# Four extra ring buffers instead of two, the last values product and the second norm by column halves, and a new table of weight work, in a fused decoder layer on 8 cores

## The chip, the cores and the metric

The kernel runs on the 8 cores of one Trainium2 chip, four to a die, all at once. Cores 2b and 2b+1 share batch element b; each computes 64 of its 128 tokens in the end. The metric is the device time in microseconds of the slowest core, the median of several runs. TensorE (PE) multiplies, VectorE (DVE) and ScalarE (ACT) work elementwise, GpSimd (POOL) makes a few scalars, and SyncE (SP) issues nearly all transfers from one queue, in order.

## The reference

Per batch element, x has 128 tokens of 1024 features. Three blocks, each added to x:

```
x = x + cross_attention(layernorm(x), mask, context, Wq, bq, Wk, bk, Wv, bv)
x = x + lightning_attention(layernorm(x), Wq, Wk, Wv, Wo, rms_w)
x = x + gated_ffn(layernorm(x), w_gate, w_up, w_down, ln_weight)
```

Cross attention has one head over 2048 keys; context rows serve as keys and as values, and the last 128 rows are replaced by the projections of the tokens. The second block has 16 heads of 64, rotary positions and a decay by distance, and an RMS norm ahead of Wo. In the third, activations are rounded to 8 bits per row and each weight matrix (4096 x 1024) to -1, 0 and 1 by its own mean of absolute values:

```
s = 1 / clip(mean(abs(w)), 1e-5);   w = clip(round(w * s), -1, 1) / s
h = silu(qx @ qw_gate) * (qx @ qw_up);   h = rms_norm(h, ln_weight)
y = quant8(h) @ qw_down
```

So nothing of a weight matrix can be rounded until all of it has landed and been summed.

## The kernel before

**Data.** Every core reads all weights and its context, 89.4 MB in all, as transfers of two kinds. A *unit* is 128 x 1024 f32 (512 KB): the cross attention's Wq, Wk, Wv (wx, 24 units, here Q0 to Q7, K0 to K7, V0 to V7), 15 context chunks of 128 rows (ctx, C0 to C14), and the second block's weights in the order k, q, v, o (wl, 32 units). An *FFN tile* is 128 x 2048 f32 (1 MB): 16 each of gate, up and down (wf, f = 0 to 47; here U0 is f = 16, and so on), which have rooms of their own in memory. Units share a ring of 4 KB-per-partition buffers: slots 0 to 7, four more (8 to 11) for the first Wq units, and RK = 2 at 176 and 180 KB, which only k4 and k5 of wl use, once. wl units otherwise go by RL = 4 slots (0 to 3). `ring_slots` (lines 50 to 67) gives each unit the slot of its group that was filled longest ago, and LAST says which unit it replaces: its load waits until TensorE has used that one (`unit_used`).

**Order of loads.** `LOADS` orders the units; GATE_BEFORE, UP_BEFORE and DOWN_BEFORE (lines 86 to 88) say ahead of how many units each FFN tile is issued. SyncE runs through this list (lines 373 to 415) and waits at each for its room: up tiles for ternaries of gate tiles (their rooms come free one by one), the last two up tiles for the last values product (`pv_done`), down tiles for ternaries of up tiles, and so on. One wait holds everything behind it.

**TensorE.** Transposes the normed tokens, projects Wq, and then for four blocks of 512 keys: scores (L997), a quarter of the K or V units (L952), the transposed probabilities (L1004), and for each of four chunks the transposes of the next block's keys (L972) and the values product in two column halves (L1024). Two evacuating copies of every transposed chunk, one by ScalarE (L493) and one by VectorE (L726), must come before the next but one chunk's transposes. Then come the second norm's transposes (L936), the projections k, q (L961, 64 rows), v, the heads, the projection o, the gate and up products (L1167) and the down products (L1201). Between the heads' small steps stand four groups of three products of a tile of ones (`keep_busy`, L946), whose results nobody reads.

**FFN weights.** Each tile is summed (ScalarE L462 with accumulation, VectorE L645), a total and a product with ones give the matrix's mean (L656, L1035, L661), the reciprocal is its scale; then each tile is scaled and rounded to int16 (ScalarE L476, or VectorE L680) and clamped to a ternary in VectorE (L687). Where this stands in the two engines' streams is written in tables: ACT_SUMS, ACT_ROUNDS, DVE_SUMS, DVE_TERNS name a point of the program and up to which tile the sums, roundings or ternaries are brought there (`weights_at(point)`); MEAN_SUM, MEAN_TAKE and MEAN_MATMUL place the mean's steps; ROUNDED_ON_DVE and SUMMED_ON_DVE divide the tiles. TWINS are pairs of down tiles rounded in one instruction of twice the width (L474, L678).

**Hidden values.** The 8-bit rounding of the gated values has four quarters of 512 columns: ScalarE scales two of them to int16 (L617), VectorE the other two (L912), and VectorE clamps all four (L919). TensorE transposes them in two lots of 1024 columns (L1190).

## Time and profile before

| | us |
|---|---|
| median of 3 runs | 317.38 (315.98 to 319.98) |
| the profiled execution | 317.23 |
| its span, core 2, the slowest | 315.4 |
| spans of the eight cores | 305.2 to 315.4 |
| busy: PE, DVE, ACT, POOL (core 2) | 249.2, 163.0, 162.3, 4.5 |
| moved by DMA | 89.83 MB, mean 285 GB/s over the span |

The span runs from the first to the last instruction of a core; the execution's own time has 1.8 us around it. Busy time of TensorE includes matmuls that wait in its pipeline. In a timeline row the first number is the start in us, the second the length of the group (of several instructions that follow each other, from the first's start to the last's end), then engine, line, operation, what it writes and reads, and the count; in square brackets stands how long the engine was idle before it and what ended that. Four matmul records are one unit: two column halves, each in two passes.

### The profile page before, as it was taken

The page shows a single profiled execution, that of the slowest core. Times are in us where ns is not written, and L with a number is a line of the kernel's source. Part 1 is how long each engine was busy: PE and PEld are TensorE (multiplying, and loading weights), DVE is VectorE, ACT ScalarE, POOL GpSimd, SP SyncE. Part 2 cuts the span into 40 slices and gives each one's busy share as a digit, 9 for nine tenths or more (in the row PEclk, how much of TensorE's full clock was granted, in tenths as well). Part 3 has the DMA queues.
Part 4 walks back from the last instruction along what each step waited for, and adds up shares of the span by engine and source line. Part 5 has one row for each costly group of instructions (what it writes and reads, how often), then busy time and mean ns, then how long its engine had stood idle before and what let it go on. Part 6 is the DMA issues. An engine that isn't in the chain of part 4 may idle for free.

```text
span 315.4 us, 2452 instructions; the slowest of 8 cores (305.2 to 315.4 us)
## 1 busy us (share of the span) xinstructions
PE 249.2 (79%) x866; PEld 117.7 (37%) x866; DVE 163.0 (52%) x211; ACT 162.3 (51%) x182; POOL 4.5 (1%) x16
## 2 busy tenths in 40 slices
PE   0699899899899898699995897785998489933093
PEld 0545544554444344354442343132473033512041
DVE  1301314134712379879434985999431060648993
ACT  1101230380217739780101993999229258996993
POOL 0000000000000000000000000000000010000000
PEclk9999988888888888688867688798699675975569
DMA  6999979999999959999999898999789999990001
GB/s 177 320 322 348 329 269 287 330 332 348 343 331 347 337 202 292 309 342 337 325 346 359 302 302 293 320 298 304 269 295 309 332 345 351 340 362 4 0 2 33
DMA packets 18766, 89.83 MB, mean 285 GB/s; under 512 B 2489, under 2 KB 2745, under 8 KB 12610
## 3 DMA queue, kind: packets, MB, share of 16 engines
q1 hardware_dynamic: 17648, 88.74, 83.9%
q10 hardware_dynamic: 1106, 0.93, 1.1%
q8 instruction: 7, 0.11, 0.2%
q14 instruction: 5, 0.04, 0.0%
HBM read 89.41 MB, written 0.26 MB: 284 GB/s over the span
## 4 chain that ended last, share of the span: by engine, by line
PE 48%; DMA 29%; ACT 12%; DVE 6%; issue 2%; SPq 1%; POOL 0%; ACTq 0%; DVEq 0%; POOLq 0%
PE ps L952 19%; DMA ring<-wl 15%; PE ps L997 8%; PE ps L1024 7%; DMA ring<-wx 6%; DMA ring<-ctx 6%; ACT w L476 5%; PE ps L972 4%; PE ps L1167 4%; ACT w L474 3%; PE ps L961 2%; ACT junk L462 2%; DMA x<-x_in 2%; PE ps L936 1%; PE ps L1142 1%
## 5 line engine op out<-in xcount | busy, mean ns | idle before, releaser
L952 PE MATMUL ps<-ring,xT 128*128 128x512 f32 x160 | 86.3, 701 | 7.9 <-DMA ring<-wl 5.2
L462 ACT ACTIVATE junk<-ffn_raw 128x2048 fp8e4<-128x2048 f32 (+1 forms) x35 | 66.1, 1888 | 10.6 <-DMA ffn_raw<-wf 8.8
L952 PEld LDWEIGHTS ps<-ring,xT 128*128 128x128 f32 x160 | 35.2, 224 | 55.6 <-issue 45.2
L476 ACT ACTIVATE w<-ffn_raw,wscale 128x2048 int16<-128x2048 f32 x26 | 49.9, 1994 | 10.2 <-DVE wscale L663 10.2
L687 DVE TENSOR_SCALAR tern<-w 128x2048 fp8e4<-128x2048 int16 (+1 forms) x38 | 42.2, 1140 | 2.3 <-ACT w L476 1.3
L1024 PE MATMUL ps<-ring,pT 128*128 128x512 f32 x60 | 36.5, 748 | 1.5 <-DVE pT L761 1.5
L645 DVE TENSOR_REDUCE absacc<-ffn_raw 128x1 f32<-128x2048 f32 x13 | 29.2, 2279 | 12.8 <-DMA ffn_raw<-wf 12.8
L997 PE MATMUL ps<-keysT,qT 128*128 128x512 f32 x64 | 33.5, 686 | 0.9 <-DVE keysT L726 0.9
L972 PE MATMUL ps<-ident,ring 128*128 128x128 f32 x120 | 18.8, 311 | 6.9 <-ACT keysT L493 3.1
L493 ACT COPY keysT<-ps 128x512 f32<-128x512 f32 x15 | 8.8, 588 | 28.1 <-PE ps L972 28.0
L972 PEld LDWEIGHTS ps<-ident,ring 128*128 128x128 f32 x120 | 16.0, 159 | 14.5 <-issue 8.2
L997 PEld LDWEIGHTS ps<-keysT,qT 128*128 128x128 f32 x64 | 13.8, 217 | 19.3 <-issue 19.3
L726 DVE COPY keysT<-ps 128x512 f32<-128x512 f32 x15 | 10.3, 689 | 19.3 <-PE ps L972 19.3
L522 ACT ACTIVATE sc<-sc,negmax 128x512 f32<-128x512 f32 x4 | 2.9, 720 | 33.7 <-DVE negmax L755 33.7
L1024 PEld LDWEIGHTS ps<-ring,pT 128*128 128x128 f32 x60 | 13.0, 237 | 14.3 <-issue 12.5
L1201 PE MATMUL ps<-tern,hqT 128*64 128x512 bf16 x64 | 10.1, 466 | 10.2 <-DVE hqT L922 8.7
L1167 PE MATMUL ps<-tern,xqT 128*64 128x512 fp8e4 x128 | 16.4, 425 | 0.7 <-ACT xqT L587 0.7
L680 DVE TENSOR_SCALAR w<-ffn_raw,wscale 128x2048 int16<-128x2048 f32 x12 | 15.4, 1281 | 0.0
L936 PE MATMUL ps<-ident,stage 128*128 128x128 f32 x16 | 3.9, 426 | 12.1 <-DVE stage L708 12.1
L961 PE MATMUL ps<-ring,oT 128*64 128x512 f32 x32 | 9.3, 719 | 5.2 <-DMA ring<-wl 5.2
L961 PE MATMUL ps<-ring,xT 128*64 128x512 f32 x32 | 10.1, 762 | 2.8 <-DMA ring<-wl 2.7
L474 ACT ACTIVATE w<-ffn_raw,wscale 128x4096 int16<-128x4096 f32 x3 | 11.0, 3702 | 2.1 <-DVE wscale L663 2.1
(148 smaller groups left out, 177.9 us busy)
## 6 DMA issues: line engine op xcount, KB each, us to landing
ffn_raw<-wf SPq DMA_DIRECT2D x48, 1024.0 KB, 15.0
ring<-wl SPq DMA_DIRECT2D x32, 512.0 KB, 6.8
ring<-wx SPq DMA_DIRECT2D x24, 512.0 KB, 14.2
ring<-ctx SPq DMA_DIRECT2D x15, 512.0 KB, 8.9
x<-x_in SPq DMA_DIRECT2D x1, 512.0 KB, 5.8
sc<-mask SPq DMA_DIRECT2D x2, 256.0 KB, 12.0
sc<-mask ACTq DMA_DIRECT2D x2, 256.0 KB, 8.7
rot<-rot_in ACTq DMA_DIRECT2D x1, 128.0 KB, 8.0
```

Source lines behind the costliest of these rows:

```text
L462: nc.scalar.activation(junk[:, cols], raw[f][:, cols], ACT.Abs, accum_out=absacc[:, f:f + 1], saturate=False).then_inc(abs_act, 1)
L474: nc.scalar.activation(w162[r], raw2[r][:].rearrange("p (h c) -> p h c", h=4), ACT.Copy, scale=wscale[:, m:m + 1]).then_inc(round_act, 1)
L476: nc.scalar.activation(w16[r], raw[r].rearrange("p (h c) -> p h c", h=2), ACT.Copy, scale=wscale[:, m:m + 1]).then_inc(round_act, 1)
L645: nc.vector.tensor_reduce(absacc[:, f:f + 1], raw[f], AX.X, ALU.add, apply_absolute_value=True).then_inc(abs_dve, 1)
L680: link(nc.vector.tensor_scalar(w16[r], raw[r].rearrange("p (h c) -> p h c", h=2), scale, 1.0, ALU.mult, ALU.min))
L687: nc.vector.tensor_scalar(tern[r][:, :, :], w16[r], -1.0, 1.0, ALU.max, ALU.min, **clamp).then_inc(ternary, 1)
L952: ins = nc.tensor.matmul(ps[:, b + h, :], lhs[:, c, :], ring[SLOT[units[c]]][:, 512 * h:512 * h + 512], start=(c == 0), stop=(stop and c = ...
L961: ins = nc.tensor.matmul(ps[OWN * h:OWN * h + OWN, b, :], lhs[:, c, 0:OWN], ring[SLOT[units[c]]][:, 512 * h:512 * h + 512], start=(c == 0) ...
L972: ins = nc.tensor.transpose(ps[:, b + c // 4, (c % 4) * P:(c % 4 + 1) * P], src[:, c * P:(c + 1) * P], ident[:])
L997: ins = nc.tensor.matmul(ps[:, 6, :], qT[:, c, :], keysT[:, c, :], start=(c == 0), stop=(c == EB - 1))
L1024: ins = nc.tensor.matmul(ps[:, 2 + h, :], pT[:, c, :], values[:, 512 * h:512 * h + 512], start=(c == 0), stop=(c == BT - 1))
L1167: ins = nc.tensor.matmul(ps[OWN * t:OWN * t + OWN, b, :], xqT[:, c, :], tern[f][:, c % 2, 512 * t:512 * t + 512], start=(c == 0), stop=(c ...
```

## The change

1. **Ring.** RK = 4: two more slots, at 160 KB (where x lies until the second norm) and 172 KB (the normed tokens). k4 to k7 of wl take these four; q units may use slots 0 to 3, 12 and 14; v and o stay as they were. The load of k6 waits for the second norm's transposes (`tx_done` 4); that of k5 for both halves of the last values product. The decays of the heads, which are written at 160 KB, wait for the last q unit's use.
2. **Last block.** Its values product runs over the first 512 columns of all four chunks and then over the second 512, each with a signal of its own; VectorE adds each half to x and takes its statistics at once, and normalises in two instructions, after each of which TensorE may transpose four blocks.
3. **Gated values.** VectorE alone scales and clamps them, in two lots of 1024 columns; ScalarE does none.
4. **No ones products.** `keep_busy` and its four calls go.
5. **Tables.** All tables of loads, sums, roundings, ternaries and means have new numbers.

The diff, without the longer of the tables:

```diff
-R, RL, RX, RK = 8, 4, 4, 2
+R, RL, RX, RK = 8, 4, 4, 4
...
-        elif ULK + RL <= k < ULK + RL + RK:
+        elif ULK + RL <= k < ULQ:
             own = range(R + RX, R + RX + RK)
+        elif k < ULQ:
+            own = range(RL)
+        elif k < ULV:
+            own = [*range(RL), R + RX, R + RX + 2]
...
-ACT_ROUNDS = {'scores2': 2, 'keys20': 12, 'keys23': 16, 'own': 35}
+ACT_ROUNDS = {'exp2': 11, 'keys22': 12, 'keys23': 16, 'own': 32, 'tokens': 36}
...
-DVE_TERNS = {'max2': 3, 'keys20': 6, 'keys21': 9, 'scores3': 16, 'krot': 32, 'hqb': 36}
-MEAN_SUM = {'hqb': 2, 'tokens': 1, 'max2': 0}
+DVE_TERNS = {'max2': 6, 'keys22': 8, 'scores3': 16, 'tokens': 18, 'krot': 32}
+MEAN_SUM = {'hqb': 2, 'tokens': 1, 'merged1': 0}
...
-ROUNDED_ON_DVE = ((0, 2, 5, 7, 10, 11, 14), (0, 4, 11), (0, 1, 2, 3, 7, 12, 14))
-SUMMED_ON_DVE = ((1, 5, 7, 8, 15), (1, 3, 5, 8, 10, 11, 15), (14,))
+ROUNDED_ON_DVE = ((0, 2, 7, 10, 11, 14), (0, 1, 6, 8), (0, 2, 3, 6, 10))
+SUMMED_ON_DVE = ((0, 2, 7, 8, 9, 11, 14), (1, 3, 8, 11, 15), (15,))
...
-        ring += [at(f"ring{R + RX + s}", 176 + 4 * s, [P, 1024], F32) for s in range(RK)]
+        ring += [at(f"ring{R + RX + s}", (176, 180, 160, 172)[s], [P, 1024], F32) for s in range(RK)]
...
-                        sp.wait_ge(pv_done, 1)
+                        sp.wait_ge(pv_done, 2)
+                    if n == ULK + RL + 2:
+                        sp.wait_ge(tx_done, 4)
...
             act.wait_ge(dist_landed, 16)
+            act.wait_ge(unit_used, ULV)
...
-            for m in (0, 2):
-                cols = slice(512 * m, 512 * m + 512)
-                act.wait_ge(hscale_done, 1)
-                nc.scalar.activation(hq16[:, cols], hw[:, cols], ACT.Copy, scale=hsc[:]).then_inc(hq16_act, 1)
...
-            dve.wait_ge(pv_done, 1)
             for h in range(2):
                 cols = slice(512 * h, 512 * h + 512)
+                dve.wait_ge(pv_done, h + 1)
                 nc.vector.scalar_tensor_tensor(x[:, cols], ps[:, 2 + h, :], rinv[:, 0:1], x[:, cols],
                                                ALU.mult, ALU.add).then_inc(x_added, 1)
-            dve.wait_ge(x_added, 2)
-            layer_stats(x)
-            normalise(stage[:], x[:], 1).then_inc(normed, 1)
+                dve.wait_ge(x_added, h + 1)
+                ins = nc.vector.bn_stats(stats[:, h, :], x[:, cols])
+            link(ins)
+            nc.vector.bn_aggr(mv[:], stats[:].rearrange("p h s -> p (h s)")).then_inc(var_ready, 1)
+            for h in range(2):
+                cols = slice(512 * h, 512 * h + 512)
+                normalise(stage[:, cols], x[:, cols], 1).then_inc(normed, 1)
...
-            for m in (1, 3):
-                cols = slice(512 * m, 512 * m + 512)
+            for m in range(2):
+                cols = slice(1024 * m, 1024 * m + 1024)
                 nc.vector.tensor_scalar(hq16[:, cols], hw[:, cols], hsc[:], 127.0, ALU.mult, ALU.min).then_inc(hq16_dve, 1)
...
+                for h, c in (itertools.product(range(2), range(BT)) if b == KB - 1 else ()):
...
-            keep_busy(5, 3)
...
-            keep_busy(4, 3)
```

**Where it moves instructions.** SyncE's queue from U12 (the first row before; k4 is the first row after) to the first q units; `ring12` to `ring15` are the RK slots, `ffn_raw28` to `ffn_raw31` the up tiles U12 to U15. Before:

```order
L412 DMA ffn_raw28_92<-wf 128x2048
L412 DMA ffn_raw29_93<-wf 128x2048
L385 DMA ring2_180<-wl 128x1024
L385 DMA ring12_190<-wl 128x1024
L385 DMA ring13_191<-wl 128x1024
L385 DMA ring3_181<-wl 128x1024
L412 DMA ffn_raw30_94<-wf 128x2048
L412 DMA ffn_raw31_95<-wf 128x2048
L385 DMA ring0_178<-wl 128x1024
L385 DMA ring1_179<-wl 128x1024
L385 DMA ring2_180<-wl 128x1024
L385 DMA ring3_181<-wl 128x1024
```

After:

```order
L392 DMA ring12_190<-wl 128x1024
L419 DMA ffn_raw28_92<-wf 128x2048
L419 DMA ffn_raw29_93<-wf 128x2048
L419 DMA ffn_raw30_94<-wf 128x2048
L392 DMA ring13_191<-wl 128x1024
L419 DMA ffn_raw31_95<-wf 128x2048
L392 DMA ring14_192<-wl 128x1024
L392 DMA ring15_193<-wl 128x1024
L392 DMA ring3_181<-wl 128x1024
L392 DMA ring0_178<-wl 128x1024
L392 DMA ring1_179<-wl 128x1024
L392 DMA ring2_180<-wl 128x1024
```

The loads of k6 and k7, which stood behind one another's used slots 3 and 0 with the two last up tiles between them, go to slots 14 and 15; the last two up tiles stand on either side of k5, and the q units begin at slot 3 instead of 1.

ScalarE around the third exponential (the row that writes `sc` and `rsum`); `w16_n` is the rounded gate tile n, `keysT` the copy of a chunk of transposed keys. Before:

```order
L462 ACTIVATE junk_201,absacc_240<-ffn_raw14_78 128x2048
L476 ACTIVATE w16_1_103<-ffn_raw1_65,wscale_243 128x2x1024
L522 ACTIVATE sc_203,rsum_236<-sc_203,negmax_235 128x512
L526 ACTIVATE alpha_237<-kmax_234,negmax_235 128x1
L493 COPY keysT_192<-ps 128x4x128
L476 ACTIVATE w16_3_105<-ffn_raw3_67,wscale_243 128x2x1024
L476 ACTIVATE w16_4_106<-ffn_raw4_68,wscale_243 128x2x1024
L476 ACTIVATE w16_6_108<-ffn_raw6_70,wscale_243 128x2x1024
L476 ACTIVATE w16_8_110<-ffn_raw8_72,wscale_243 128x2x1024
L476 ACTIVATE w16_9_111<-ffn_raw9_73,wscale_243 128x2x1024
L493 COPY keysT_192<-ps 128x4x128 x2
```

After:

```order
L469 ACTIVATE junk_203,absacc_242<-ffn_raw15_79 128x2048
L529 ACTIVATE sc_205,rsum_238<-sc_205,negmax_237 128x512
L533 ACTIVATE alpha_239<-kmax_236,negmax_237 128x1
L483 ACTIVATE w16_1_103<-ffn_raw1_65,wscale_245 128x2x1024
L483 ACTIVATE w16_3_105<-ffn_raw3_67,wscale_245 128x2x1024
L483 ACTIVATE w16_4_106<-ffn_raw4_68,wscale_245 128x2x1024
L483 ACTIVATE w16_5_107<-ffn_raw5_69,wscale_245 128x2x1024
L483 ACTIVATE w16_6_108<-ffn_raw6_70,wscale_245 128x2x1024
L483 ACTIVATE w16_8_110<-ffn_raw8_72,wscale_245 128x2x1024
L483 ACTIVATE w16_9_111<-ffn_raw9_73,wscale_245 128x2x1024
L500 COPY keysT_194<-ps 128x4x128 x2
L469 ACTIVATE junk_203,absacc_242<-ffn_raw16_80 128x2048
```

Seven roundings, tile 5 now among them, stand between the exponential and the first key copy; before it was one ahead of the exponential and five behind the first copy.

VectorE from the rounding of the gated values (`hq16`) to the first ternary of the down matrix; `absacc` takes the sums. Before:

```order
L912 TENSOR_SCALAR hq16_221<-hw_215,scalars_249 128x512 x2
L919 TENSOR_SCALAR hqb_222<-hq16_221 128x512 x4
L645 TENSOR_REDUCE absacc_240<-ffn_raw45_53 128x1
L641 TENSOR_REDUCE absacc_240<-ffn_raw47_101 128x1
L656 TENSOR_REDUCE tot_241<-absacc_240 128x1
L661 TENSOR_SCALAR wmean_242<-ps 128x1
L663 RECIPROCAL wscale_243<-wmean_242 128x1
L678 TENSOR_SCALAR w16_32_54<-ffn_raw32_49,wscale_243 128x4x1024
```

After:

```order
L920 TENSOR_SCALAR hq16_223<-hw_217,scalars_251 128x1024
L922 TENSOR_SCALAR hqb_224<-hq16_223 128x1024
L920 TENSOR_SCALAR hq16_223<-hw_217,scalars_251 128x1024
L922 TENSOR_SCALAR hqb_224<-hq16_223 128x1024
L645 TENSOR_REDUCE absacc_242<-ffn_raw47_101 128x1
L660 TENSOR_REDUCE tot_243<-absacc_242 128x1
L665 TENSOR_SCALAR wmean_244<-ps 128x1
L667 RECIPROCAL wscale_245<-wmean_244 128x1
L925 COPY hqT_225<-ps 128x1024
L928 TENSOR_SCALAR scalars_251<-amax_246,wmean_244 128x1
L682 TENSOR_SCALAR w16_32_54<-ffn_raw32_49,wscale_245 128x4x1024
```

A whole tile's sum has left VectorE, and the copy of the transposed hidden values (`hqT`) now stands ahead of the first down roundings; before it stood behind three tiles' worth of them.

## Rows read from the trace of the kernel before

**Rows 1.** The view by cores: span and mean granted clock.

```profile
core 2: 315.4 us, clock 0.809
...
core 4: 305.2 us, clock 0.903
```

**Rows 2.** The page, rate of the transfers in 40 equal slices of the span.

```profile
GB/s 177 320 322 348 329 269 287 330 332 348 343 331 347 337 202 292 309 342 337 325 346 359 302 302 293 320 298 304 269 295 309 332 345 351 340 362 4 0 2 33
```

**Rows 3.** Busy time by windows, core 2: PE, PEld, DVE, ACT, POOL, granted clock, DMA share, rate.

```profile
47.00:62.00 15.00, 13.03 (x47) 7.36 (x46) 4.87 (x5) 2.73 (x4) 0.00 (x0) 0.81 0.99 307
110.00:150.00 40.00, 34.35 (x91) 17.09 (x92) 34.02 (x36) 22.79 (x21) 0.00 (x0) 0.79 0.90 297
150.00:180.00 30.00, 25.55 (x53) 10.85 (x52) 16.41 (x24) 8.24 (x12) 0.75 (x2) 0.71 0.99 344
180.00:232.00 52.00, 43.73 (x123) 17.56 (x123) 39.75 (x37) 38.52 (x42) 0.00 (x0) 0.84 0.89 290
232.00:250.00 18.00, 12.08 (x105) 6.80 (x104) 2.64 (x8) 9.82 (x15) 0.74 (x2) 0.90 0.99 312
250.00:284.00 34.00, 27.25 (x154) 11.71 (x150) 13.94 (x32) 25.61 (x33) 1.78 (x4) 0.75 0.98 350
```

**Rows 4.** The same windows view of core 4.

```profile
110.00:150.00 40.00, 33.38 (x97) 15.80 (x95) 34.26 (x38) 23.38 (x23) 0.00 (x0) 0.92 0.91 306
180.00:232.00 52.00, 40.11 (x193) 18.89 (x193) 35.09 (x42) 35.47 (x46) 0.74 (x2) 0.97 0.94 320
```

**Rows 5.** Timeline of SyncE's queue, core 2: start us, length from first issue to last, count.

```profile
154.56 24.19 SPq L385 DMA_DIRECT2D ring<-wl  x4
...
180.52 27.77 SPq L385 DMA_DIRECT2D ring<-wl  x13
```

**Rows 6.** Timeline of core 2 at the second norm.

```profile
167.12 1.41 DVE L795 SCALAR_TENSOR_TENSOR x<-ps,rinv,x 128x512 f32<-128x512 f32 x2 [6.37 <-PE ps L1024]
168.57 1.29 DVE L702 BATCH_NORM_STATS2 stats<-x 128x6 f32<-128x512 f32 x2
...
171.06 0.81 DVE L708 TENSOR_SCALAR stage<-x,mv,rstd 128x1024 f32<-128x1024 f32 x1 [0.96 <-POOL rstd L441]
171.92 1.97 PE L936 MATMUL ps<-ident,stage 128*128 128x128 f32 x8 [2.05 <-DVE stage L708]
```

**Rows 7.** Timeline of core 2 at the third block of keys.

```profile
114.00 2.00 ACT L476 ACTIVATE w<-ffn_raw,wscale 128x2048 int16<-128x2048 f32 x1 [4.95 <-DVE wscale L663]
...
119.47 9.58 ACT L476 ACTIVATE w<-ffn_raw,wscale 128x2048 int16<-128x2048 f32 x5
...
123.21 1.23 PE L972 MATMUL ps<-ident,ring 128*128 128x128 f32 x8
...
129.63 1.49 PE L972 MATMUL ps<-ident,ring 128*128 128x128 f32 x8 [3.09 <-ACT keysT L493]
```

**Rows 8.** Timeline of core 2 from the last hidden products to the down mean.

```profile
283.19 1.91 ACT L462 ACTIVATE junk<-ffn_raw 128x2048 fp8e4<-128x2048 f32 x1
...
284.49 0.88 DVE L912 TENSOR_SCALAR hq<-hw,scalars 128x512 int16<-128x512 f32 x2
...
285.10 1.32 ACT L617 ACTIVATE hq<-hw,scalars 128x512 int16<-128x512 f32 x2
285.84 1.11 DVE L919 TENSOR_SCALAR hqb<-hq 128x512 bf16<-128x512 int16 x4 [0.46 <-ACT hq L617]
...
286.86 2.28 DVE L645 TENSOR_REDUCE absacc<-ffn_raw 128x1 f32<-128x2048 f32 x1
...
290.38 0.17 DVE L656 TENSOR_REDUCE tot<-absacc 128x1 f32<-128x17 f32 x1
```

**Rows 9.** Timeline of TensorE, core 2, at the v products and behind them.

```profile
209.26 7.13 PE L952 MATMUL ps<-ring,xT 128*128 128x512 f32 x16 [0.31 <-DMA ring<-wl]
219.73 10.20 PE L952 MATMUL ps<-ring,xT 128*128 128x512 f32 x16 [3.33 <-DMA ring<-wl]
...
231.24 2.00 PE L1105 MATMUL ps<-lqT,lkT 64*128 64x64 f32 x32 [0.21 <-ACT lqT L559]
```

More of the change, by code:

```diff
@@ L1 @@
+import itertools
 import math
@@ L423, in _ @@
         def _(pool):
-            nc.gpsimd.memset(ones[:], 1.0).then_inc(ones_made, 1)
+            nc.gpsimd.memset(ones[:], 1.0).then_inc(consts_made, 1)
             nc.gpsimd.memset(mhalf[:], -0.5).then_inc(pchain, 1)
@@ L909, in _ @@
             dve.wait_ge(hscale_done, 1)
-            for m in (1, 3):
-                cols = slice(512 * m, 512 * m + 512)
+            for m in range(2):
+                cols = slice(1024 * m, 1024 * m + 1024)
                 nc.vector.tensor_scalar(hq16[:, cols], hw[:, cols], hsc[:], 127.0, ALU.mult, ALU.min).then_inc(hq16_dve, 1)
-            for m in range(4):
-                cols = slice(512 * m, 512 * m + 512)
-                if m % 2 == 0:
-                    dve.wait_ge(hq16_act, m // 2 + 1)
-                else:
-                    dve.wait_ge(hq16_dve, m // 2 + 1)
+                dve.wait_ge(hq16_dve, m + 1)
                 nc.vector.tensor_scalar(hqb[:, cols], hq16[:, cols], -128.0, 127.0, ALU.max, ALU.min).then_inc(hq_done, 1)
@@ L941, in transpose_tokens @@
                 pe.wait_ge(xT_dve, n + 1)
-            def keep_busy(b, n):
-                for _ in range(n):
-                    nc.tensor.matmul(ps[:, b, 0:P], ones[:], ones[:], start=True, stop=True)
             def project(units, b, chunks, lhs, stop=True):
@@ L1010, in block_values @@
                     ins.then_inc(v_done, 1)
-                for c in range(BT):
+                for h, c in (itertools.product(range(2), range(BT)) if b == KB - 1 else ()):
+                    t = BT * b + c
+                    if c == 0 and not h:
+                        pe.wait_ge(pT_ready, b + 1)
+                        pe.wait_ge(merged, b)
+                    if t == VT:
+                        pe.wait_ge(vnew_done, h + 1)
+                    ins = nc.tensor.matmul(ps[:, 2 + h, :], pT[:, c, :], (ring[SLOT[UC[t]]] if t < VT else vnew)[:, 512 * h:512 * h + 512],
+                                           start=(c == 0), stop=(c == BT - 1))
+                    if c == BT - 1:
+                        ins.then_inc(pv_done, 1)
+                    elif h:
+                        ins.then_inc(unit_used, 1)
+                    if h:
+                        mean_at(f"values{b}{c}")
+                for c in (range(BT) if b < KB - 1 else ()):
                     t = BT * b + c
@@ L1019, in block_values @@
                             pe.wait_ge(merged, b)
-                    if t == VT:
-                        pe.wait_ge(vnew_done, 2)
-                    values = ring[SLOT[UC[t]]] if t < VT else vnew
                     for h in range(2):
-                        ins = nc.tensor.matmul(ps[:, 2 + h, :], pT[:, c, :], values[:, 512 * h:512 * h + 512],
+                        ins = nc.tensor.matmul(ps[:, 2 + h, :], pT[:, c, :], ring[SLOT[UC[t]]][:, 512 * h:512 * h + 512],
                                                start=(c == 0), stop=(c == BT - 1))
-                    if t < VT:
-                        ins.then_inc(unit_used, 1)
+                    ins.then_inc(unit_used, 1)
                     mean_at(f"values{b}{c}")
-                if b == KB - 1:
-                    ins.then_inc(pv_done, 1)
             def mean_weight(m):
@@ L1153, in _ @@
             spread(3)
-            pe.wait_ge(consts_made, 1)
+            pe.wait_ge(consts_made, 2)
             pe.wait_ge(xq_done, 1)
```

26 lines of the change are left out of this document (12 added, 14 removed).

## The prediction

> **What bounds the kernel now.** I began with the cores. The eight spans lie between 305.2 and 315.4 us; core 2, the slowest, is the one profiled, and core 4 is the fastest [rows 1]. In the page's forty slices of 7.9 us the DMA rate stands between 269 and 362 GB/s in all but one from the second to the 36th, and from the 37th on nothing lands [rows 2]. So there are two parts: a stream of transfers, and a tail in which nothing lands. The last transfers bring the down weights, whose mean must be known before any of them can be rounded, so the tail is of fixed work and starts where the stream ends.
>
> The windows say how good the stream is. At 150:180 it runs at 344 GB/s, at 250:284 at 350 [rows 3]; I take 345 as full. Missing time is then length times (1 - rate/345): in 47:62, 15 x 38/345 = 1.7 us; in 110:150, 40 x 48/345 = 5.6; in 180:232, 52 x 55/345 = 8.3; in 232:250, 18 x 33/345 = 1.7. Together 17.3 us in which the engines had too little queued. Core 4 misses 4.5 and 3.8 us in the second and third of these [rows 4]. That is most of what sets it apart from core 2. TensorE is busy in these stretches too, but 8.3 of 52 us it is not [rows 3]: it and the stream wait for each other through the ring.
>
> **The two ring buffers.** SyncE's queue shows the mechanism [rows 5]: four wl loads issued at 154.56 take 24.19 us, the last of them held until the first k unit is used, until 154.56 + 24.19 = 178.75, and the U loads behind it wait as long though their own condition (the last values product, behind which VectorE adds at 167.12 [rows 6]) had long come. After 180.52 thirteen ring loads take 27.77 us, each waiting for a use: 13 x 0.524 MB / 27.77 us = 245 GB/s. Afterwards the loads of k6 and k7 go to the new slots and wait only for the second norm's transposes, over at about 171.9 + 2.0 = 173.9; the two U loads pass at about 167; k6 is issued 4.5 us sooner, k7 about 6, and q0 is no longer behind a used k unit at the fourth place but the sixth. Backlog at 180 is then about 3 us instead of none, and in the q part it is six deep. The v units have four slots as before, so something stays open there: of 8.3 us I take 7.2 as recovered (bounds: 0, if v sets the pace throughout, and 8.3).
>
> **The new order of loads.** One gate load now stands ahead of the context chunk that waits for a used k unit, and fills the hole at 47:62: 1.2 of 1.7 us (0 to 1.7). Between 110 and 150 the U loads are released one by one by finished ternaries, and this remains; what moves is that the gate mean is ready sooner (its last sum stands on ScalarE ahead of the third exponential, and its product is behind v1's, whose load comes sooner by the 1.2 us) and the first U loads go ahead of a V load. 1.5 of 5.6 us (bounds -6.0, worked out under the second rival, and 5.6). In 232:250 a down load stands among the o loads sooner: 0.9 of 1.7 (0 to 1.7). Sum of the stream: 7.2 + 1.2 + 1.5 + 0.9 = 10.8 us.
>
> **The roundings placed anew.** ScalarE now makes seven roundings between the third exponential and the first key copy; before it made one ahead of the exponential and five after the first copy, 9.58 us [rows 7], behind which TensorE waited 3.09 us until 129.63 for a copy. Seven cost 7 x 1.92 = 13.4 us. The scale was there at 114.00; if it comes 2.4 us sooner, they run from 111.6 to 125.0, and the second chunk's transposes can follow a copy of 0.6 later, at 125.6, where they were at 123.21. From the second to the third lie 129.63 - 123.21 - 3.09 = 3.3 us without the wait, so the third's come at 128.9 instead of 129.63. VectorE makes six ternaries instead of three ahead of the copy of the probabilities, each after its rounding; the sixth rounded by ScalarE's fourth, at 119.3, ends near 120.5, and TensorE waits for that copy as it did before. So this costs TensorE about as much as it gives, 2.4 at one chunk and -0.7 at the next. I take nothing, since the stream had 180 filled by then with its own backlog.
>
> **Second norm by halves.** Before, 1.41 us of adding and 1.29 of statistics follow the last product, then 0.81 of normalising [rows 6]. By halves, with the first half of each beside products or transposes, 0.71 + 0.65 + 0.33 = 1.7 us go. They end on TensorE's k products, and the loads behind these are the 7.2 us already taken, so nothing is added (if TensorE paces the k part after all, 1.7 more).
>
> **The tail.** Before: VectorE and ScalarE quantise (0.88, 1.32 and 1.11 us), VectorE then sums one whole matrix (2.28) and half of the last (some 1.2), and the total stands at 290.38 [rows 8]. After: VectorE quantises alone, in instructions of 1024 columns, which the trace does not show. Each lies between one and two of 512, so the four cost between 1.44 and 2.87 us; I take 2.5, near the upper end, as waits stand between. From 284.49 that is 287.0, and the half sum makes 288.2. ScalarE, free of its 1.32, sums the whole matrix from 285.1 to 287.0 (1.91 like the one before it) and its half to 288.1, with the reading of each sum to 288.4. The total is at 288.5: 1.9 us gained (1.5 to 2.3 with the bounds). The roundings after it keep their weight: on ScalarE a pair costs two singles, and four pairs and two singles replace three and four, ten matrices each. Nothing there.
>
> **The ones products.** They go at four places. Behind the first the products wait 0.21 us more for a copy of ScalarE [rows 9]: it lay under a wait, as the others do beside steps of VectorE and ScalarE as short. Cost and gain 0; what they may do to the clock is a rival.
>
> **Sum.** 10.8 + 1.9 = 12.7 us. The profiled execution took 317.23 us for its span of 315.4, hardly other than the median, 317.38. 317.2 - 12.7 = 304.5 us. Core 4's 305.2 with holes of its own supports it: the change takes from the slow cores what core 4 never lost. A difference below 2% of 317.4, 6.3 us, is about what a measurement of this kernel can't tell from none.
>
> **Rivals.**
> The holes move (0.20). TensorE paces v and o, whose slots are not more; half of the 8.3 us returns there, and 232:250 and 110:150 give nothing: 317.2 - 1.9 - 1.2 - 3.6 = 310.5 us. For it: 84% of 180:232 is TensorE busy [rows 3]. Against: core 4 reaches 320 GB/s there with the old ring [rows 4].
> The middle gives it back (0.13). If the gate scale comes no sooner than before, at 114.0, and the exponential stays ahead of the roundings (1 us), the first key copy ends at 114.0 + 1.0 + 13.4 + 0.6 = 129.0 and the third chunk's transposes come at 132.3, 2.7 us later than 129.63; the ternaries that release the fifth and sixth U loads now stand a chunk later, another 3.3 us, and the 1.5 us are not there: 304.5 + 7.5 = 312 us. For it: the 3.09 us stall already there [rows 7]. Against: backlog in 150:180 was full, which hides part.
> The clock falls (0.05), the one that ends slower. Sixteen products of v took 7.13 us at a granted clock of 1.00 and 10.20 where it was partly 0.50 [rows 9], that is the 1.2 GHz level; a v unit (four of them) is 1.8 us at full clock and double at half. If TensorE stays at the lower level from q to o, 8 x 1.8 for v and 16 x 0.9 for q and o make 28.6 us: 333 us. It cancels the gain from 45% of that stretch on, and is over 2% slower from about two thirds. The place is the chain from the last v product to the first of o, where the removed products stood and where TensorE now idles between small steps. Against: before, the granted clock was 0.90 in 232:250 and 0.84 in 180:232, longer without such products [rows 3]. The Trainium skill, in TensorE: Matmul & The Clock Gate, section on HAM oscillation, says that gaps in which the array idles send it back to the lower clock, and so that more gaps here make what follows slower; by that rule alone the eight o units would pay up to 7.2 us, and the sum would be 311.7 us.
>
> **How the numbers follow.** Forecast 0.62, rivals 0.20, 0.13, 0.05. Predicted 304.5 us. Low: all bounds of the stream at their good ends add 1.1 + 0.5 + 0.8 and about 3 of the 110:150 stretch, and the norm's 1.7 less overlap: 298. High: it reaches past both middle rivals, 313. Faster by over 2% (below 311.0): the forecast's nearly whole share, most of the first rival, a little of the second: 0.80. Within 2%: 0.15. Slower: 0.05.
>
> **What would show it.** 180:232 at 330 GB/s or more, no stop of SyncE near 154 to 178, the k6 load issued near 174 or before; the total of the down mean at 276 to 279 us; the tail from there to the end as long as now. It is wrong if the stream still ends near 284, if TensorE's wait for key copies exceeds 6 us, or if the granted clock in 200:250 lies near 0.5.

## The result, and the profile after

The changed kernel takes 313.77 us (median of 4 executions, 312.74 to 314.50) against 318.68 for the kernel before in the same comparison: ratio 0.987, 95% interval 0.983 to 0.992. Forecast were 304.5 us. The 318.68 counts an execution of 321.99 us that fell in a slower state, and the ratio leaves it out (mean of the other three 317.78). So the change gains some 4 to 5 us where 12.7 were forecast: clear of none, and under 2%. On another chip (run e5 below) the ratio was 0.990 (0.986 to 0.993).

The view by cores of the changed kernel; its execution took 313.88 us, and core 6 is the one profiled:

```profile
core 0: 308.4 us, clock 0.886
core 1: 310.4 us, clock 0.866
core 2: 308.2 us, clock 0.875
core 3: 305.8 us, clock 0.892
core 4: 306.4 us, clock 0.883
core 5: 310.0 us, clock 0.892
core 6: 312.1 us, clock 0.876
core 7: 308.5 us, clock 0.881
```

Core 2 went from 315.4 [rows 1] to 308.2, 7.2 of the 12.7 us. But core 4 went from 305.2 to 306.4, and core 6, 307.3 before, is now the slowest. The mean of the eight fell from 310.2 to 308.7 only. More than half of what was predicted came on that core; the time is set by another.

Busy time by windows, the changed kernel, core 2 (columns as in rows 3):

```profile
47.00:62.00 15.00, 13.77 (x53) 7.19 (x51) 3.10 (x6) 6.36 (x9) 0.00 (x0) 1.00 0.98 286
110.00:150.00 40.00, 31.41 (x94) 15.49 (x95) 32.97 (x37) 31.57 (x30) 0.00 (x0) 0.91 0.91 295
180.00:232.00 52.00, 39.63 (x142) 16.35 (x142) 34.55 (x36) 31.59 (x37) 0.00 (x0) 0.93 1.00 326
```

The same view of core 6:

```profile
47.00:62.00 15.00, 11.51 (x52) 6.68 (x53) 2.77 (x4) 5.76 (x8) 0.00 (x0) 1.00 1.01 341
110.00:150.00 40.00, 31.35 (x94) 15.60 (x95) 32.78 (x37) 31.48 (x30) 0.00 (x0) 0.91 0.92 287
180.00:232.00 52.00, 38.26 (x109) 14.86 (x108) 33.27 (x35) 31.77 (x37) 0.00 (x0) 0.90 0.97 313
232.00:250.00 18.00, 15.28 (x100) 7.80 (x97) 3.16 (x9) 9.93 (x15) 0.74 (x2) 0.72 0.98 315
```

From 180 to 232 us core 2 moves 326 GB/s where it moved 290 [rows 3], but from 110 to 150 it moves 295 and core 6 287: that hole is as deep as it was. SyncE's queue, core 2 (start us, from first issue to last, count):

```profile
154.13 14.31 SPq L419 DMA_DIRECT2D ffn_raw<-wf  x3
168.49 0.62 SPq L392 DMA_DIRECT2D ring<-wl  x1
169.16 0.49 SPq L419 DMA_DIRECT2D ffn_raw<-wf  x1
172.55 31.56 SPq L392 DMA_DIRECT2D ring<-wl  x13
```

The stop of 24.19 us [rows 5] is now one of 14.31 (for the last values product), and the k6 load goes out at 172.5: the mechanism is as predicted. But what it buys is seen at TensorE, core 6:

```profile
186.24 2.93 PE L951 MATMUL ps<-ring,xT 128*128 128x512 f32 x4 [2.22 <-DMA ring<-wl]
190.77 3.55 PE L951 MATMUL ps<-ring,xT 128*128 128x512 f32 x4 [1.60 <-DMA ring<-wl]
```

It still waits for k units. They are issued earlier and land when they did: on core 2 the k7 load landed at 192.5 before (12.0 us after its issue) and lands at 191.1 now (18.2 us after it); the mean of the eight cores is 190.3 before and 191.1 now. A load issued earlier into a full stream only waits longer.

The end of the chain of waits of the changed kernel, core 6 (start us, us, what), is ScalarE's from 271.84 us, where the view begins, but for one step of VectorE (0.76 us at 278.18); below its last pieces stand timeline rows of ScalarE and VectorE from the first silu on:

```profile
283.96 2.01 ACT junk L469 x2
...
286.06 1.16 ACT junk L469 x2
...
287.24 0.18 DVE tot L660
```

```profile
263.98 0.69 ACT L606 ACTIVATE hid<-ps,scalars 128x512 f32<-128x512 f32 x1
264.56 1.90 ACT L469 ACTIVATE junk<-ffn_raw 128x2048 fp8e4<-128x2048 f32 x1
266.65 1.91 ACT L469 ACTIVATE junk<-ffn_raw 128x2048 fp8e4<-128x2048 f32 x1
268.74 1.91 ACT L469 ACTIVATE junk<-ffn_raw 128x2048 fp8e4<-128x2048 f32 x1
270.65 0.67 ACT L606 ACTIVATE hid<-ps,scalars 128x512 f32<-128x512 f32 x1
...
271.42 0.75 DVE L894 SCALAR_TENSOR_TENSOR hid<-ps,scalars,hid 128x512 f32<-128x512 f32 x1 [4.43 <-ACT hid L606]
...
283.18 0.75 DVE L920 TENSOR_SCALAR hq<-hw,scalars 128x1024 int16<-128x1024 f32 x1
283.97 0.43 DVE L922 TENSOR_SCALAR hqb<-hq 128x1024 bf16<-128x1024 int16 x1
284.31 0.75 DVE L920 TENSOR_SCALAR hq<-hw,scalars 128x1024 int16<-128x1024 f32 x1
285.10 0.43 DVE L922 TENSOR_SCALAR hqb<-hq 128x1024 bf16<-128x1024 int16 x1
285.44 1.21 DVE L645 TENSOR_REDUCE absacc<-ffn_raw 128x1 f32<-128x1024 f32 x1
287.24 0.17 DVE L660 TENSOR_REDUCE tot<-absacc 128x1 f32<-128x17 f32 x1 [0.59 <-ACT junk L469]
```

The quantisation on VectorE takes 2.4 us (2.5 forecast), since the wide instructions take 0.75 and 0.43 each; shared by both engines it took 2.5 (from 284.49 to 286.95 [rows 8]), so by itself it gains 0.1. VectorE is done at 286.6 and waits 0.59 for ScalarE, whose last three whole sums and half sum follow each other with hardly a gap. From the first silu to the total core 2 took 290.38 - 267.20 = 23.2 us before, and core 6 takes 287.24 - 263.98 = 23.3 now: the 1.9 us of the tail are not there.

### The profile page after: what moved, and what is told of

Read it like the earlier page. It is cut to its first block and busy times, and to the rows that moved or that the text cites. A ratio compares the mean times of both kernels' runs of the same rounds, so it can differ in the third digit from the quotient of the medians.

```text
span 312.1 us, 2405 instructions; the slowest of 8 cores (305.8 to 312.1 us)
## 1 busy us (share of the span) xinstructions
PE 231.4 (74%) x842; PEld 107.7 (35%) x842; DVE 161.7 (52%) x210; ACT 162.6 (52%) x181; POOL 4.4 (1%) x16
## 5 line engine op out<-in xcount | busy, mean ns | idle before, releaser
L951 PE MATMUL ps<-ring,xT 128*128 128x512 f32 x160 | 80.5, 654 | 18.3 <-DMA ring<-wl 10.3
L951 PEld LDWEIGHTS ps<-ring,xT 128*128 128x128 f32 x160 | 32.0, 207 | 61.6 <-issue 35.4
L483 ACT ACTIVATE w<-ffn_raw,wscale 128x2048 int16<-128x2048 f32 x24 | 45.9, 1991 | 8.4 <-DVE wscale L667 8.4
L1035 PE MATMUL ps<-ring,pT 128*128 128x512 f32 x48 | 26.2, 674 | 6.2 <-DVE pT L765 6.2
L996 PE MATMUL ps<-keysT,qT 128*128 128x512 f32 x64 | 28.4, 596 | 2.4 <-issue 1.1
L684 DVE TENSOR_SCALAR w<-ffn_raw,wscale 128x2048 int16<-128x2048 f32 x14 | 17.9, 1282 | 0.1
L481 ACT ACTIVATE w<-ffn_raw,wscale 128x4096 int16<-128x4096 f32 x4 | 14.6, 3698 | 0.4 <-DVE wscale L667 0.4
L1035 PEld LDWEIGHTS ps<-ring,pT 128*128 128x128 f32 x48 | 9.2, 214 | 13.3 <-issue 6.8
L894 DVE SCALAR_TENSOR_TENSOR hid<-ps,scalars,hid 128x512 f32<-128x512 f32 x4 | 3.0, 749 | 15.8 <-ACT hid L606 15.8
L1171 PEld LDWEIGHTS ps<-tern,xqT 128*64 128x64 bf16 x128 | 7.4, 118 | 9.4 <-issue 1.7
```

What stands on the lines that cost most here:

```text
L481: nc.scalar.activation(w162[r], raw2[r][:].rearrange("p (h c) -> p h c", h=4), ACT.Copy, scale=wscale[:, m:m + 1]).then_inc(round_act, 1)
L483: nc.scalar.activation(w16[r], raw[r].rearrange("p (h c) -> p h c", h=2), ACT.Copy, scale=wscale[:, m:m + 1]).then_inc(round_act, 1)
L684: link(nc.vector.tensor_scalar(w16[r], raw[r].rearrange("p (h c) -> p h c", h=2), scale, 1.0, ALU.mult, ALU.min))
L951: ins = nc.tensor.matmul(ps[:, b + h, :], lhs[:, c, :], ring[SLOT[units[c]]][:, 512 * h:512 * h + 512], start=(c == 0), stop=(stop and c = ...
L996: ins = nc.tensor.matmul(ps[:, 6, :], qT[:, c, :], keysT[:, c, :], start=(c == 0), stop=(c == EB - 1))
L1035: ins = nc.tensor.matmul(ps[:, 2 + h, :], pT[:, c, :], ring[SLOT[UC[t]]][:, 512 * h:512 * h + 512], start=(c == 0), stop=(c == BT - 1))
```

## The experiments

Two measures beside the medians. **Mean span**: of the eight cores, over the executions of a kernel, always beside that of the kernel before on the same chip. **Lag**: the bytes landed by a time t on all eight cores together, and how much sooner the transfers-only kernel e1 had landed as many. The lag grows in a hole and hardly shrinks where the stream is full. Since e1 ran on one chip, once, a row's growth from one time to the next says more than its level. Lag, last landing and total are of the one profiled execution (means of cores):

```
                        lag at (us)                  last    total   median   ratio to
                        110   150   180   230        landing (down)  us       before
before                  1.0   4.5   4.8   9.1        281.3   285.1   318.68
changed                 0.9   5.5   5.9   7.5        280.4   283.8   313.77   0.987
e5  changed again       0.5   5.3   5.4   6.2        278.6   282.7   312.99   0.990
e3  ring alone          2.2   6.2   6.5   8.1        280.6   284.0   316.00   0.986
e4  without ring        0.6   5.3   5.6   9.8        282.7   286.3   319.55   0.998
e6  old places          1.0   4.0   3.9   5.4        277.2   280.7   312.03   0.989
e7  whole norm          0.2   4.4   4.4   5.7        278.3   281.7   313.26   0.988
e12 ones back           0.4   5.1   5.6   6.4        278.9   282.7   313.02   0.981
e11 quantise on both    0.8   5.7   6.1   7.7        279.9   286.6   315.99   0.990
e2  two sums moved      0.6   5.5   5.7   6.8        279.7   281.2   310.64   0.973
e9  e2 again            1.1   5.3   5.6   7.2        279.7   281.5   311.97   0.980
e15 e2 again            1.0   4.8   5.3   6.5        279.5   280.9   311.77   0.978
e8  e2, late up loads  -0.1   4.3   4.2   7.5        279.6   282.4   313.12   0.990
e10 e2, old places      3.7   6.8   7.1   8.2        281.0   282.4   315.05   0.987
e13 e10, new gate       0.7   5.5   5.7   7.2        279.2   280.9   311.83   0.976
e14 e2, old up loads    0.8   7.5   8.2  10.0        282.9   284.5   314.02   0.984
```

e1 to e4 ran on one chip, e5 to e8 on a second (where the kernel before was faster: mean span 310.0 against 312.6 to 312.7 on the others), e9 to e12 on a third, e13 to e15 on a fourth; the chip of the first two rows is not on record. Across chips ratios and mean spans say more than medians.

**e1, the transfers alone.** SyncE's block as changed, with a wait for the landing of what stood in the buffer in place of every wait for its use; all other engines' blocks and the output's computation are left out.

> This kernel leaves the whole computation out: only SyncE's transfers of the changed kernel are left (x, 71 ring units of 0.52 MB, 48 feed-forward units of 1.05 MB, 88.1 MB a core), in the changed kernel's order, each waiting only for the landing of what stood in its place. Theory S (the prediction's: a core's queue runs at 345 GB/s whenever it holds transfers, so that all that is missing are holes): every core ends at 6 + 88.1/0.345 = 261 us, all within 2 us of each other, and the changed kernel's last landing at 283 us has 22 us of holes in it. Rival P (the rate is shared by several cores, so that a hole of one core is filled by another): no core holds 345 while all run; the sum of the eight cores lies near the 2,600 to 2,650 GB/s that the changed kernel shows from 200 to 250 us, the median end is 88.1/0.328 + 6 = 275 us, the cores end some 5 to 10 us apart, and less than 10 us of the changed kernel's time is left to gain in the stream.

Measured: 275.93 us, spans 270.1 to 274.2. Its windows on core 2:

```profile
110.00:150.00 40.00, 0.00 (x0) 1.00 1.00 328
150.00:180.00 30.00, 0.00 (x0) 1.00 0.99 341
180.00:232.00 52.00, 0.00 (x0) 1.00 1.00 336
```

Mean of the eight cores in the five windows of the prediction: 340, 334, 341, 332, 334 GB/s. So 345 is not what a core gets, least in 180:232. With nothing computed the last transfer lands at 272.3 us on the mean of the cores, 8.1 before the changed kernel's 280.4 and not 22: rival P, though its rate (328) was too low and the cores end 4 us apart, not 5 to 10. Where a core gets more, its neighbour gets less, as two cores of the kernel before show, core 6 first and then core 7:

```profile
272.00:274.00 2.00, 0.00 (x0) 0.01 (x1) 1.77 (x5) 1.70 (x3) 0.00 (x0) 1.00 0.99 332
278.00:280.00 2.00, 1.69 (x16) 1.62 (x16) 1.88 (x5) 0.95 (x2) 0.00 (x0) 0.50 0.06 25
280.00:282.00 2.00, 0.20 (x2) 0.00 (x0) 2.00 (x2) 1.45 (x3) 0.00 (x0) 0.50 0.00 0
```

```profile
272.00:274.00 2.00, 2.00 (x22) 1.03 (x20) 1.81 (x3) 1.22 (x4) 0.00 (x0) 1.00 1.02 356
278.00:280.00 2.00, 0.03 (x2) 0.00 (x0) 0.83 (x2) 1.73 (x6) 0.00 (x0) 1.00 1.04 438
280.00:282.00 2.00, 0.27 (x2) 0.30 (x2) 1.51 (x4) 1.91 (x3) 0.00 (x0) 0.68 0.98 414
```

While both have transfers they move 332 and 356 GB/s; when core 6 has all but landed its last, core 7 goes at 438 and 414. In 45 executions of the kernel before on these chips the spans of two cores of a pair (0 and 1, 2 and 3, ...), each less the mean of its execution, correlate with -0.55 to -0.73, those of cores of different pairs with -0.06 on the mean (as they stand, -0.29 to -0.63 and 0.09); a core differs from the mean of its execution by 3.5 us (standard deviation), the mean of a pair by 1.4; and each of the eight was the slowest at least twice. The Trainium skill, HBM Reference, Specifications (TRN2), says that the two cores of a memory domain share its bandwidth and that a core alone gets more than its share; the rows above agree (438 beside 25). Its share of 358 GB/s a core is more than the 332 to 341 measured here with all eight going; the measurement decides.

**e2, two sums off ScalarE.**

```diff
-SUMMED_ON_DVE = (..., (15,))
+SUMMED_ON_DVE = (..., (9, 11, 15))
+DVE_SUMS: 'hidden0': 42, 'hidden2': 44
```

> The changed kernel with two of ScalarE's sums of the down projection (units 9 and 11) on VectorE, after the first and the third gated block. Theory A (from the first silu on ScalarE is the row that sets the total: 7 sums of 2.1 us, 4 silus, 4 squares, the half sum): ScalarE is 4.2 us shorter, and the total then follows the last landing; it comes 1.5 to 2.5 us earlier than in the changed kernel (mean over the cores 283.8, so 281.5 to 282.3) and the time is 311.5. Rival B (the last landing sets the total, whatever ScalarE does): the total moves by less than 0.5 us and the time stays at 313.8. Rival C (VectorE's sums, 2.3 us each, come in between the gated blocks, delay the multiplications and so ScalarE's squares): the total comes 1 us later, 314.8.

Measured: 310.64 us, total at 281.2. Theory A. On its core 7:

```profile
264.70 1.91 ACT L469 ACTIVATE junk<-ffn_raw 128x2048 fp8e4<-128x2048 f32 x1
266.62 0.67 ACT L606 ACTIVATE hid<-ps,scalars 128x512 f32<-128x512 f32 x1
...
280.22 1.91 ACT L469 ACTIVATE junk<-ffn_raw 128x2048 fp8e4<-128x2048 f32 x1 [0.36 <-DMA ffn_raw<-wf]
282.64 1.06 ACT L469 ACTIVATE junk<-ffn_raw 128x1024 fp8e4<-128x1024 f32 x1 [0.42 <-DMA ffn_raw<-wf]
...
283.96 0.17 DVE L660 TENSOR_REDUCE tot<-absacc 128x1 f32<-128x17 f32 x1
```

ScalarE now waits for the transfers at its last sums, and the total is 1.5 us behind the last landing on the mean, where it was 3.4 in the changed kernel and 3.8 before (1.8 and 1.4 in e9 and e15, the same kernel). That is 1.9 us less than in the changed kernel, the amount that the prediction had expected of the tail, but by other means.

**e3 and e4, the ring.** e3 is the kernel before with the changed ring_slots(), the four addresses, the wait for tx_done 4 and that of the decays for ULV. e4 is the changed kernel with these taken back.

> The kernel before with the two more ring buffers and their waits alone (its own orders of loads, sums and roundings; second norm, tail and ones products as before). Theory S (holes of one core's queue are worth their length; the prediction counted 7.2 us for this part): the last landing comes 5 to 7 us earlier on every core and the time is 311 to 313. Rival P (cores share what rate there is): 0 to 2 us earlier, time 316.5 to 318.5.

> The changed kernel with its ring of k loads cut back to the two buffers of the kernel before (all else as changed). Theory S: 5 to 7 us slower than the changed kernel, 319 to 321, and the rate from 180 to 230 us falls back to some 290 GB/s on the slowest core. Rival P: 0.5 to 2 us slower, 314.5 to 316, since the other cores take up the rate that one leaves.

Measured: e3 316.00, ratio 0.986 (0.982 to 0.991), mean span 308.6 against 312.6: 4.0 us. e4 319.55, ratio 0.998 (0.994 to 1.002), mean span 312.2. e3 lies between the theories' numbers, nearer to P's. e4's median lies in theory S's (319 to 321), but set against the kernel before on its own chip it is 2.5 to 3.5 us behind the changed kernel (0.998 against 0.990 and 0.987), again between them; its slowest core moves 301 GB/s from 180 to 230 us. From 180 to 230 us the lag grows by 4.3 and 4.2 us without the buffers (before, e4) and by 1.6, 1.6 and 0.8 with them (e3, changed, e5): 2.9 us. By ratios the ring is worth 2.5 to 4.4 us, which is about all that the change gains: without it the changed kernel is as fast as the kernel before.

**e5 to e7, the places and the norm.** e6 has the kernel before's tables (GATE_BEFORE to SUMMED_ON_DVE) under the changed code; e7 has the last values product and the second norm whole.

> The changed kernel itself, on the same chip as the next three, so that they can be set against it. All theories: 313 to 315.

> The changed kernel with the kernel before's numbers for the loads of gate, up and down, for the sums, the roundings, the ternaries and the means (nothing placed anew), and with its ring, halves, quantisation on VectorE and no ones products. The prediction gave the new places 3.6 us (gate ahead of the fifteenth context unit 1.2, up loads 1.5, 232 to 250 us 0.9). Theory S: 3 to 4 us slower than the changed kernel, 317 to 318. Rival P (the stream is at what the cores share for most of the time, so the places only move holes): within 1 us of the changed kernel, 313 to 315. Rival Q (the new places cost something: ScalarE's two more sums ahead of the total, and the up loads that stand ahead of the k loads): 1 to 2.5 us faster, 311.3 to 312.8.

> The changed kernel with the last values product and the second norm whole, as in the kernel before. The prediction counted the halves at nothing, since the transfers behind them are behind a full queue (1.7 us shorter chain, hidden). Theory N: within 0.7 us of the changed kernel. Rival M (the k loads wait for buffers that are freed by the k product, so an earlier start of it frees them earlier): 1 to 1.7 us slower, and the last k load lands that much later (191.1 to 192.5).

Measured: 312.99, 312.03 and 313.26; mean spans 307.5, 306.4 and 307.4 (before 310.0). The norm by halves is worth nothing, as predicted (Theory N). The new places gained nothing on this chip, and rather lost 1 us (rival Q), though the intervals of e5 and e6 overlap. e6 also shows the changed quantisation under the old sums: the total is 3.5 us behind the last landing, as before, with VectorE's whole sum (2.28 us) and half sum still behind the quantisation.

**e8, up units 14 and 15 behind the last k unit**, on e2: the last two of UP_BEFORE 47, 47 and not 44, 45.

> The kernel with two sums on VectorE (the second run) with the last two up units (14 and 15) loaded behind the last k unit and not ahead of k5 and k6. Theory K (the k product waits for k6 and k7, 2.2 and 1.6 us, because 2 x 3.1 us of up loads stand ahead): k7 lands 5 to 6 us earlier, q, v and o loads are freed earlier, the last down unit lands 1 to 2 us earlier, and the time is 309 to 309.8. Rival S (the bytes are the same and the queue was full, so the end doesn't move): 310.2 to 311. Rival L (the up units' total then comes later and the up ternaries, which free the rooms of the down units, with it): 311.5 to 313.

Measured: 313.12, ratio 0.990 against 0.973 to 0.980 of e2: slower by 1.2 to 2.5 us by the medians, by 3 to 5 by the ratios. k7 lands at 183.4 and not 190.7, and the q loads behind it no sooner (204.2 for the last, 203.9 in e2); the up total comes at 191.8 and not 190.0. Rival L's number, and the up total comes later as it says. The bytes are the same, and the loads behind k7 gain nothing. The rest of its path was not followed: the last landing is where it was in e2, but the total is 2.8 us behind it and not 1.4 to 1.8.

**e9 to e12.** e10 is e2's tail under the kernel before's tables; e11 the changed kernel with the kernel before's four-part quantisation; e12 with its ones products.

> The second run's kernel once more (two sums of the down projection on VectorE), to be set against the next three on the same chip and against the changed kernel through the mean span of the eight cores. Theory A: 0.973 to 0.98 of the kernel before, some 2.5 us under the changed kernel (ratio 0.987 to 0.990). Rival: the 3.1 us of the second run came from that chip, and it is within 1 us of the changed kernel, ratio 0.987 to 0.990.

> The two best parts together: the kernel before's places and numbers (sixth run) with down units 9 and 11 summed on VectorE and the half sum of the last unit ahead of the transposed copy. Theory (the two gains add: 1.2 us in the stream by the mean span of the cores, 2.5 us at the total): 1 to 1.5 us under the run before this one, ratio to the kernel before 0.965 to 0.975, 308 to 310. Rival (the total then waits for the last landing in both, and the landing is set by the cores' shared rate): as the run before this one.

> The changed kernel with the gated values quantised on both engines in four parts, as in the kernel before, and all sums where the changed kernel has them. Theory A (ScalarE sets the total and its last sum stands ahead of its two parts of the quantisation): the total comes when it came (within 0.5 us) and the time is that of the changed kernel. Prediction's view (the parts on VectorE save 1.9 us ahead of the total): 1.5 to 2 us slower than the changed kernel.

> The changed kernel with the kernel before's four groups of three ones products on TensorE. Theory (they run while TensorE waits, and cost and give nothing): within 0.7 us of the changed kernel, granted clock as in the changed kernel. Rival (they keep the clock up where the o and gate products follow): 1 us faster. Other rival (they delay the products behind them by 12 x 0.2 us): 1 us slower.

Measured: 311.97, 315.05, 315.99, 313.02. e9 holds; its interval, 0.974 to 0.985, is just below e5's and e11's, but overlaps the changed kernel's first one (0.983 to 0.992). The ones products show no effect beyond the noise: 0.981 (0.975 to 0.987) against the changed kernel's 0.987 and 0.990 on other chips, mean granted clock 0.853 (0.848 in e9). A gain of 1 us from having them, as the rival said, is not excluded, as the changed kernel itself did not run on this chip. e10 failed: the two gains did not add, it is 3.1 us slower than e9 (1.0 by the mean span). Its lag at 110 us is 3.7 where all kernels with the new gate places have 1.1 or less, and its rate from 47 to 62 us is 288 GB/s on the mean of the cores (316 in e9). e11 failed as well, and shows what my theory had left out, here on its core 7:

```profile
285.40 1.06 ACT L469 ACTIVATE junk<-ffn_raw 128x1024 fp8e4<-128x1024 f32 x1
...
286.45 1.32 ACT L625 ACTIVATE hq<-hw,scalars 128x512 int16<-128x512 f32 x2
```

```profile
287.19 1.11 DVE L931 TENSOR_SCALAR hqb<-hq 128x512 bf16<-128x512 int16 x4 [3.79 <-ACT hq L625]
```

With the half sum of the last unit ahead of them (the changed place, 'squared3': 48), ScalarE's two parts come behind the last landing, and VectorE waits 3.79 us for them. The total is 6.7 us behind the last landing instead of 3.4 to 4.2, and the time is 3.0 us over e12's on the same chip. So the quantisation on VectorE is worth some 3 us in the changed order; it pays for what that order puts on ScalarE (two more whole sums, 4.2 us, and the half sum ahead of the quantisation), and nothing is left over.

**e13 to e15, which places.** e13 is e10 with the changed GATE_BEFORE, e14 is e2 with the old UP_BEFORE, e15 e2 once more.

> The tenth run's kernel (the kernel before's places and numbers, tail sums on VectorE) with the changed kernel's places for the gate loads alone. Lag is meant as the time by which the bytes landed on all eight cores together are behind the transfers-only kernel. Theory G (the gate places close the hole at 40 to 60 us, and the rest of the new places loses 1 us from 110 to 150): lag 0.5 to 1.1 us at 110 us and not 3.7, 4 to 4.5 at 150 us and not 5 to 5.5, total at 279.5 on the mean and the time 1 to 2 us under e15. Rival V (the differences at 110 us are from chip to chip, not of the places): lag 2 or more at 110 us, time as e15 or up to 3 us over it.

> The second run's kernel (changed kernel with two sums of the down projection on VectorE) with the kernel before's places for the up loads alone. Theory U (the first up load, which waits for a ternary, stands ahead of V4 and keeps it back): the growth of the lag from 110 to 150 us falls from 4.6 to 3.5 us and the time is 1 us under e15. Rival T (the growth comes from when the ternaries are made, that is from the places of roundings and the mean): growth 4.4 to 5 us, time as e15 within 0.7.

> The second run's kernel, as the reference of the two above on the same chip: 0.973 to 0.98 of the kernel before; lag 0.5 to 1.1 us at 110 us, growth to 150 us 4.3 to 4.9 us.

Measured: 311.83, 314.02, 311.77. e13: lag 0.7 at 110 us, so theory G for the hole (e10 had 3.7), and ratio 0.976 against e10's 0.987, though on another chip; but the lag at 150 is 5.5 and not 4 to 4.5, and it equals e15 instead of beating it. e14 fails for theory U and for its rival: the old up places under the new sums and ternaries let the lag grow by 6.7 us from 110 to 150, not by 3.5. That loads, roundings and ternaries must fit together is the likely reason; it was not tested. In all kernels with the new gate places but e14 the growth from 110 to 150 is 3.8 to 4.9, with the old ones 3.0 to 4.0: about 1 us of what the gate loads win by 110 us is lost again by 150, whichever up places are behind them.

## Why the prediction was wrong

**What bounds the kernel: half right.** A stream and a tail whose part from the total to the end is fixed: right; that part is 25.0 us before (315.4 - 290.38) and 24.9 now. "I take 345 as full", and missing time read from the slowest core: wrong, and the largest error. In 180:232 the mean of the cores was 304 GB/s, of 332 that the transfers alone reach there: 4.4 us missing and not the 8.3 of core 2 against 345. The slowest core tends to be the one whose neighbour got more in that execution; "Core 4 misses 4.5 and 3.8 us [...] the change takes from the slow cores what core 4 never lost" took a draw for a property.

**The two ring buffers, 7.2 us: mechanism right, size wrong.** The k loads go out as early as said; SyncE's stop for the last values product stays (until 168.4), so the sign "no stop of SyncE near 154 to 178" did not hold, nor did 330 GB/s in 180:232 (322 on the mean). The growth of the lag from 180 to 230 us shrank by 2.9 us of the 4.3 there, and the time by 2.5 to 4.4: the hole was half of what was read, and part of it stayed.

**The new order of loads, 3.6 us: wrong.** The 1.2 us for the gate loads: the hole from 47 to 62 us closes (324 GB/s on the mean against 314; e10, e13), in the executions by 0 to 3 us at 110 us. That is of the size said or more, but some 1 us of it goes back by 150. The 1.5 us for 110:150 came out with the other sign: 301 GB/s on the mean before, 292 after, 1.0 us lost. They rested on a gate scale ready 2.4 us sooner; on core 2 it came at 113.8 before and 113.7 now, on the mean of the cores 0.7 us later (113.2 against 112.6). Here the rival "the middle gives it back" had the right stretch and the right condition; its 7.5 us were too much. The 0.9 us for 232:250 are not there (336 and 334 GB/s). Whether all new places together gain stays open: they lost 1 us on the second chip (e5, e6) and gained 3 on the third (e9, e10).

**Second norm by halves: 0, right** (e7). **Ones products: 0**, within the noise of e12.

**The roundings placed anew, 0: a step was missed.** "TensorE waits for that copy as it did before" is not so. Core 2, the changed kernel, and below it the kernel before:

```profile
118.99 4.83 DVE L691 TENSOR_SCALAR tern<-w 128x2048 fp8e4<-128x2048 int16 x4
123.73 0.68 DVE L765 COPY pT<-ps 128x512 f32<-128x512 f32 x1
124.47 3.78 PE L1035 MATMUL ps<-ring,pT 128*128 128x512 f32 x4 [6.18 <-DVE pT L765]
```

```profile
120.99 2.39 PE L1024 MATMUL ps<-ring,pT 128*128 128x512 f32 x4 [1.51 <-DVE pT L761]
```

The sixth ternary was to end near 120.5, by ScalarE's roundings alone. VectorE's own two roundings and six ternaries fill 113.87 to 123.7, so the copy of the probabilities comes then, and TensorE waits for it 5.2 to 6.2 us on all eight cores (1.4 to 2.4 before). The third chunk's transposes begin at 131.45 and not 128.9. What this costs in the time is not shown: e13, with the old roundings and a wait of 1.3 to 2.6 us, has the same growth of the lag from 110 to 150 us.

**The tail, 1.9 us: wrong.** The step "ScalarE, free of its 1.32, sums the whole matrix from 285.1 to 287.0" looked at what VectorE was freed of and not at ScalarE's whole row: behind the first silu it has eight whole sums where it had six, 4.2 us more, and loses 1.3. One of the two the prediction had moved there itself; the other, 2.1 us, it did not count, and that is about its 1.9. e2 takes two sums away, and the 1.9 us appear.

**The clock rival.** From 232 to 250 us the mean granted clock fell from 0.82 to 0.77, and the stretch's rate stayed (336, 334): a slower TensorE lay behind transfers. The ones products stood in this stretch. The three profiled kernels that have them show 0.82, 0.87 and 0.85 there on the mean of the cores (before, e3, e12), the others 0.70 to 0.83. The Trainium skill (TensorE: Matmul & The Clock Gate, HAM oscillation) says that idle gaps bring the lower clock; these numbers lean that way. Over the whole kernel a lower clock goes with a longer span: pairs of cores at a mean of 0.85 or less took 310.0 us in the changed kernel's four executions and 307.9 in e5, the pairs above it 308.0 and 306.8. That is 1 to 2 us; the 7.2 us that the prediction worked out for that rule, and the rival's 28.6 (as written, 8 x 1.8 + 16 x 0.9 is 28.8), don't appear in any run.

Of the numbers: 10.8 us of stream measured 3 to 4, and 1.9 of tail 0 to 0.4. The rival "the holes move", 310.5 us, halved the ring and kept the tail, and came nearest in its reasoning; the 312 of "the middle gives it back" is nearer to 313.77, but keeps all 7.2 us of the ring and has 6.0 lost from 110 to 150 where 1.0 was, so that is luck.

## What to carry over

When several cores stream at once, measure holes as the mean over cores, and against a run of the transfers alone; the slowest core of one profile overstates what any of them can win back. Before an engine is relieved at the end of a chain, add up the whole row of the other engine in that stretch, and count what the same change's tables put there: two sums of 2.1 us on the wrong engine ate this gain, as six ternaries in one engine's row held up a copy that another waited for; moving the sums (e2) makes the best kernel found, 310.6 to 312.0 us, 0.973 to 0.980 of the kernel before. Two more buffers pay for the hole that they close and no more: once the stream is full, an earlier issue is only a longer wait for the landing.

## What was not expected

The two cores of a pair trade time: one ends early where the other ends late, by 5.7 us on the mean in the kernel before and 3.8 in the other kernels that compute. The slowest core was 4.3 to 5.0 us over the mean of its execution in the kernel before, still 4.1 to 4.8 with the ring and the old gate places (e3, e6, e10) or the new places without the ring (e4), and 2.8 to 3.4 with both (all others): part of the gain lies in this alone, and why the spread shrinks was not found. And with the old gate places the lag at 110 us was anything from 1.0 to 3.7 us (before, e3, e6, e10), by execution and chip, with the new ones 1.1 at most: the old order may be the one whose time varies more, on four executions too few to say.
